# Four dense products as one chain of a hundred steps, and the degrees summed beside attention

### What is the reference?

```python
def reference(x, src, dst, ...):
    edge_index = jnp.stack([src, dst])            # 53125 edges, sorted by dst
    # attention over the graph: xp = x @ W, softmax over the edges of each node, + bias, relu
    x = x + _L0_gnn_ref(_layernorm(x, axis=-1), edge_index, ...)
    x = x + _L0_ffn_ref(_layernorm(x, axis=-1)[None], W_r, W_k, W_v, mu_r, mu_k)[0]
    x = x + _L1_gnn_ref(_layernorm(x, axis=-1), edge_index, L1_gnn_W, L1_gnn_b)
    # one of 8 experts, chosen by the kernel: x @ W[idx] + b[idx]
    x = x + _L1_ffn_ref(_layernorm(x, axis=-1)[None], ...)[0]
    return x

# inside _L0_ffn_ref: three products
    x_prev = jnp.concatenate([jnp.zeros((B, 1, C), x.dtype), x[:, :-1, :]], axis=1)
    xr = mu_r * x + (1.0 - mu_r) * x_prev
    xk = mu_k * x + (1.0 - mu_k) * x_prev
    r = jax.nn.sigmoid(jnp.einsum('btc,dc->btd', xr, W_r))
    k = jnp.einsum('btc,dc->btd', xk, W_k)
    k_act = jnp.square(jax.nn.relu(k))
    out = r * jnp.einsum('btc,dc->btd', k_act, W_v)

# inside _L1_gnn_ref: one product, then a propagation scaled by the degrees
    h = jnp.einsum('nd,od->no', x, W) + b
    deg = jnp.zeros((num_nodes,), dtype=h.dtype).at[row].add(1.0)
    deg_inv_sqrt = deg ** (-0.5)
    norm = deg_inv_sqrt[row] * deg_inv_sqrt[col]
    out = jax.ops.segment_sum(norm[:, None] * h[col], row, num_segments=num_nodes)
```

### What does the change do?

The stages `Mix`, `Value` and `GcnProject` become one stage, `mix_chain`, with no barrier inside. Its 100 steps are four passes of 25 tiles, in the order k, r, v, h. There are two sets of split weights; during the steps 2 to 16 of a pass one block of 128 rows of the next pass's weights is loaded, rounded and split in every second step. The raw weights have two buffers instead of three (`Mix`) or eight (`GcnProject`). A row tile is normalised once instead of twice: the normalised tile is copied, shifted by one row, from one place in SBUF to another by DMA, and it is stored in DRAM, where the r pass reads it again. The transposed rows have one PSUM buffer instead of two. GpSimd no longer mixes rows. The bias of the h product is multiplied by the scale of the degrees at the end, and the rows are scaled when they are normalised.

The counts are no longer loaded and summed in `Value`. In `gat`, VectorE adds the count rows of a tile, as 16-bit integers, at the first of its two visits (25 additions of 3125 columns); TensorE sums over the partitions after unit 96 of 100.

```diff
--- before.py
+++ after.py
...
 RUN_FIRST = [RUN_OF.index(r) for r in range(RUN_OF[-1] + 1)]
 
...
+        total = sb("total", [P, NODES], U16)
+        total_f = sb("total_f", [P, NODES], F32)
...
                 def load_counts(v):
                     g, b = VISITS[v]
                     reach(sp, weighted, 4 * (v - 2))
+                    reach(sp, total_made, sum(1 for n in NEW_VISITS if n <= v - 3))
                     if v == 0:
                         sp.wait_ge(compared, WINDOWS)
                         sp.wait_ge(rows_made, BANKS)
@@ -1232,6 +1255,29 @@
                     nc.vector.tensor_scalar(gone[:, :], cnt[:, v % 3, :], 0.0, MASKED, ALU.is_equal, ALU.mult
                                             ).then_inc(gone_made, 1)
 
+                def add_total(v):
+                    n = NEW_VISITS.index(v)
+                    if n == 0:
+                        nc.vector.tensor_copy(total[:, :], cnt[:, v % 3, :]).then_inc(total_made, 1)
+                        return
+                    dve.wait_ge(total_made, n)
+                    nc.vector.tensor_tensor(total[:, :], total[:, :], cnt[:, v % 3, :], ALU.add).then_inc(total_made, 1)
+
...
@@ -1300,11 +1348,17 @@
                         maximum(u + 3)
                     if u + 1 < UNITS:
                         weigh(u + 1)
+                    if u % 2 == 0 and u // 2 in NEW_VISITS:
+                        add_total(u // 2)
+                    degree_steps(u)
                     if u >= 1:
                         finish(u - 1)
                     if u + 2 < UNITS:
                         leaky(u + 2)
                 finish(UNITS - 1)
+                for u in range(UNITS, SUM_UNIT + 6):
+                    degree_steps(u)
+                dve.wait_ge(many_made, 1)
...
+                pool.wait_ge(consts_set, 2)
+                pool.wait_ge(degree_made, 1)
+                nc.gpsimd.tensor_tensor(dinv[:, :], degree[:, :], half[:, :], ALU.pow).then_inc(dinv_made, 1)
+                pool.wait_ge(dinv_made, 1)
...
-class Mix(Dense):
-
-    raw_bufs, ahead, out_bufs = 3, 1, 1
...
+                    if u == SUM_UNIT:
+                        pe.wait_ge(total_cast, 1)
+                        pe.wait_ge(consts_set, 2)
+                        for b in range(NB):
+                            last = nc.tensor.matmul(degrees[:, b, :], total_f[:, b * P:(b + 1) * P], ones[:, :],
+                                                    start=True, stop=True)
+                        last.then_inc(degrees_summed, 1)
+                    if u == SUM_UNIT + 3:
+                        pe.wait_ge(over_made, 1)
+                        nc.tensor.matmul(over_sums, ones[:, :], over[:, :], start=True, stop=True
+                                         ).then_inc(over_summed, 1)
...
+def mix_chain(nc, sem, ident, x1, wk, wr, wv, wg, mu_r, mu_k, bias, dinv, xn, k, r, x2, h):
...
+        w_hi = sb("w_hi", [128, 2, KC, D], F32R)
+        w_lo = sb("w_lo", [128, 2, KC, D], F32R)
+        w_raw = sb("w_raw", [128, 2, D], F32)
+        x_hi = sb("x_hi", [128, 2, KC, P], F32R)
+        x_lo = sb("x_lo", [128, 2, KC, P], F32R)
+        op = sb("op", [P, 2, D], F32)
+        xa = sb("xa", [P, 2, D], F32)
+        xb = sb("xb", [P, 2, D], F32)
+        xc = sb("xc", [P, 2, D], F32)
+        out_sb = sb("out", [P, 2, D], F32)
+        mu = sb("mu", [P, 2, D], F32)
...
+        flat = ctx.enter_context(nc.psum_tensor("chain_flat", [128, KC, 128], F32))
+        acc = ctx.enter_context(nc.psum_tensor("chain_acc", [128, 2, D], F32))
...
+        def weight_chunks(s):
+
+            p, t = split_step(s)
+            if p + 1 < PASSES and t >= 2 and t % 2 == 0 and t // 2 <= KC:
+                return [(p + 1) * KC + t // 2 - 1]
+            return []
...
+            @block.sync
+            def _(sp):
+                def load_w(g):
+                    p, c = divmod(g, KC)
+                    if g >= 2:
+                        sp.wait_ge(w_lo_made, g - 1)
+                    sp.dma_start(w_raw[:, g % 2, :], weights[p][c * 128:(c + 1) * 128, :]).then_inc(raw_in[g % 2], 16)
+
...
+                def shift(s):
+                    p, t = split_step(s)
+                    if p != K_PASS:
+                        return
+                    sp.wait_ge(normed, t + 1)
+                    if t == 0:
+                        sp.wait_ge(zero_made, 1)
+                    reach(sp, diff_made, t - 1)
+                    reach(sp, prepared, t - 1)
+                    sp.dma_start(xb[1:WIDE, s % 2, :], xa[0:WIDE - 1, s % 2, :]).then_inc(shifted[s % 2], 16)
+                    sp.dma_start(xb[WIDE:P, s % 2, :], xa[WIDE - 1:P - 1, s % 2, :]).then_inc(shifted[s % 2], 16)
+                    if t == 2:
+                        sp.wait_ge(zero_out, 16)
+                    if t >= 1:
+                        sp.dma_start(xb[0:1, s % 2, :], xa[P - 1:P, (s - 1) % 2, :]).then_inc(shifted[s % 2], 16)
+                    rows_dma(sp, xn[1 + t * P:1 + (t + 1) * P], xa[:, s % 2, :], xn_out[s % 2])
+
...
+                load_raw(0)
+                load_raw(1)
+                load_w(0)
+                rows_dma(sp, mu[:, 0, :], mu_k.partition_broadcast(P), mu_in[0])
+                load_w(1)
+                sp.wait_ge(zero_made, 1)
+                sp.dma_start(xn[0:1, :], xb[0:1, 0, :]).then_inc(zero_out, 16)
+                shift(0)
+                load_raw(2)
+                shift(1)
+                load_raw(3)
+                for g in range(2, 5):
+                    load_w(g)
+                shift(2)
+                load_raw(4)
+                for g in range(5, KC):
+                    load_w(g)
+                shift(3)
+                load_raw(5)
+                rows_dma(sp, mu[:, 1, :], mu_r.partition_broadcast(P), mu_in[1])
+                for s in range(STEPS):
+                    if s == R_PASS * NB:
+                        sp.wait_ge(prepared, NB)
+                        rows_dma(sp, mu[:, 0, :], bias.partition_broadcast(P), bias_in)
+                    if s + 3 < STEPS:
+                        load_pair(s + 3)
+                    if s + 2 < STEPS:
+                        load_op(s + 2)
+                        for g in weight_chunks(s + 2):
+                            load_w(g)
+                    if s >= 1:
+                        store(s - 1)
+                    if s + 4 < STEPS:
+                        shift(s + 4)
+                    if s + 6 < G_PASS * NB:
+                        load_raw(s + 6)
+                    if s + 4 >= G_PASS * NB:
+                        load_raw(s + 4)
+                    if s + 1 < STEPS:
+                        load_late(s + 1)
+                store(STEPS - 1)
+                for b in range(2):
+                    sp.wait_ge(out_sem[b], ROWS_SEM * (STEPS // 2))
...
+            @block.vector
+            def _(dve):
...
+                def normalise(s):
+                    if s >= STEPS or not norms(s // NB):
+                        return
+                    p, t = split_step(s)
+                    n = norm_no(s)
+                    b = n % 2
+                    if p == G_PASS:
+                        dve.wait_ge(scaled_made, t + 1)
+                        dve.wait_ge(flattened, s - 1)
+                        out, by = op, scaled[:, b, :]
+                    else:
+                        dve.wait_ge(rstd_made, n + 1)
+                        if t >= 2:
+                            dve.wait_ge(shifted[t % 2], shift_done(t - 2))
+                            dve.wait_ge(shifted[(t - 1) % 2], shift_done(t - 1))
+                            dve.wait_ge(xn_out[t % 2], ROWS_SEM * (t // 2))
+                            dve.wait_ge(diff_made, t - 1)
+                        out, by = xa, rstd[:, b, :]
+                    nc.vector.tensor_scalar(out[:, s % 2, :], xc[:, s % 2, :], moments[:, b, 0:1], by, ALU.subtract, ALU.mult
+                                            ).then_inc(normed, 1)
+
+                def mix(s):
+                    if s >= STEPS:
+                        return
+                    p, t = split_step(s)
+                    if p == K_PASS:
+                        dve.wait_ge(shifted[s % 2], shift_done(t))
+                    elif p == R_PASS:
+                        dve.wait_ge(xa_in[s % 2], ROWS_SEM * wide_loads(s))
+                        dve.wait_ge(xb_in[s % 2], ROWS_SEM * wide_loads(s))
+                    else:
+                        return
+                    reach(dve, prepared, s)
+                    nc.vector.tensor_tensor(part[:, :], xa[:, s % 2, :], xb[:, s % 2, :], ALU.subtract).then_inc(diff_made, 1)
+                    dve.wait_ge(diff_made, s + 1)
+                    if t == 0:
+                        dve.wait_ge(mu_in[p], ROWS_SEM)
+                    reach(dve, flattened, s - 1)
+                    nc.vector.tensor_tensor(op[:, s % 2, :], part[:, :], mu[:, p, :], ALU.mult).then_inc(share_made, 1)
...
```

(120 more changed lines are left out.)

439 lines of the change are left out of this document (235 added, 204 removed).

### What did one profiled run look like?

How to read it: one execution, slowest core, us unless ns; L and a number is a source line. 1 busy time by engine, 2 the same in 40 slices (tenths; PEclk the granted TensorE clock), 3 DMA queues, 4 the chain that set the end, 5 groups by cost and what they waited for, 6 DMA issues and landing times. The chain is left out here.

```text
span 4285.5 us, 52165 instructions
## 1 busy us (share of the span) xinstructions
PE 3890.9 (91%) x18567; PEld 3195.5 (75%) x18567; DVE 2581.2 (60%) x3763; ACT 1414.9 (33%) x1444; POOL 1564.6 (37%) x614
## 2 busy tenths in 40 slices
PE   5999599999999999995999996997996998997899
PEld 3667588887888888883888884886885776776787
DVE  6998687887887887865444443554443333333544
ACT  1111466665665666652222221001112222222100
POOL 0466798997988888202333330000000000000000
PEclk8999899999999999996999998998998998999999
DMA  8665645236254647544232326884224666764322
GB/s 246 100 70 64 120 79 98 50 70 119 43 98 79 124 89 139 128 89 137 83 91 78 91 70 181 237 237 133 86 86 106 116 109 133 118 111 96 105 85 68
DMA packets 518830, 467.12 MB, mean 109 GB/s; under 512 B 371741, under 2 KB 422043, under 8 KB 516647
## 3 DMA queue, kind: packets, MB, share of 16 engines
q1 hardware_dynamic: 341846, 463.66, 44.9%
q0 software_dynamic: 176800, 1.07, 4.8%
HBM read 341.14 MB, written 122.53 MB: 108 GB/s over the span
## 5 line engine op out<-in xcount | busy, mean ns | idle before, releaser
L1343 POOL DMA_INDIRECT counts<-gat_add,gat_cell x425 | 1306.6, 3074 | 431.3 <-issue 273.4
L1416 PE MATMUL gat_acc<-gat_xp,gat_flipped 125*125 125x257 f32 x5000 | 1231.3, 383 | 3.1 <-ACT gat_flipped L1001 2.1
L1416 PEld LDWEIGHTS gat_acc<-gat_xp,gat_flipped 125*125 125x125 f32 x5000 | 884.9, 190 | 109.0 <-ACT gat_flipped L1001 3.6
L1001 ACT ACTIVATE gat_flipped<-gat_turned 125x375 f32<-125x375 f32 (+1 forms) x800 | 372.8, 494 | 515.3 <-PE gat_turned L1404 515.3
L1404 PEld LDWEIGHTS gat_turned<-ident,gat_wt 125*125 125x125 f32 x2500 | 401.1, 190 | 148.9 <-DVE gat_wt L1263 57.7
L1404 PE MATMUL gat_turned<-ident,gat_wt 125*125 125x125 f32 x2500 | 408.0, 275 | 96.0 <-DVE gat_wt L1263 96.0
L1256 DVE SCALAR_TENSOR_TENSOR gat_wt<-gat_wt 125x3125 f32<-125x3125 f32 x100 | 341.5, 3415 | 112.0 <-ACT gat_wt L989 111.9
L444 POOL TENSOR_TENSOR exp_x_rstd<-exp_x_var,exp_x_minus_half 125x1 f32<-125x1 f32 x25 | 13.6, 542 | 987.4 <-DVE exp_x_var L426 987.4
L1845 PE MATMUL prop_acc<-prop_hh,prop_c_hi 125*125 125x512 f32 x1250 | 311.0, 405 | 67.1 <-ACT prop_hh L1785 55.7
L1263 DVE TENSOR_TENSOR gat_wt<-gat_wt,gat_cnt 125x1625 f32<-125x1625 f32 x200 | 347.7, 1780 | 6.5 <-ACT gat_wt L995 6.5
L1241 DVE CUSTOM_DVE_ANT_0 gat_wt<-gat_srow,gat_gone 125x3125 f32<-125x3125 f32 x100 | 341.1, 3411 | 7.6 <-DMA gat_srow<-score_rows 1.3
(11 more groups left out here) (209 smaller groups left out, 5754.2 us busy)
## 6 DMA issues: line engine op xcount, KB each, us to landing
gat_cnt<-counts SPq DMA_DIRECT2D x50, 683.6 KB
prop_cnt<-counts SPq DMA_DIRECT2D x50, 683.6 KB
gat_xp<-xp SPq DMA_DIRECT2D x15, 1456.0 KB
gat_xp<-xp SPq DMA_DIRECT2D x15, 1344.0 KB
gat_srow<-score_rows SPq DMA_DIRECT2D x14, 1367.2 KB
val_cnt<-counts SPq DMA_DIRECT2D x25, 683.6 KB
counts<-gat_eye SPq DMA_DIRECT2D x5, 2735.2 KB
gat_x<-in_x SPq DMA_DIRECT2D x25, 448.0 KB
```

Source lines behind the costliest of these rows:

```text
L1001: nc.scalar.activation(flipped[:, c % BUFS, 0:CHUNKS[c], :], turned[0:P, c % BUFS, 0:CHUNKS[c], 0:P], ACT.Copy).then_inc(chunk_flipped, 1)
L1343: nc.gpsimd.indirect_dma_start(counts, bass.IndirectOffsetOnAxis(cell[:, q:q + 1], 0), add[:, q:q + 1], None, compute_op=ALU.add).then_inc ...
L1416: last = nc.tensor.matmul(acc[0:P, j, 0:C + 1], flipped[:, c % BUFS, b - START[c], :], xps[j][:, b, :], start=(b == 0), stop=(b == NB - 1))
```

### How fast was the old version?

| | before |
|---|---|
| median of three runs | 4287.07 us |
| the profiled execution | 4287.29 us |
| its span in the trace | 4285.5 us |
| TensorE (PE) busy | 3890.9 us, 91% |
| VectorE (DVE) busy | 2581.2 us, 60% |
| ScalarE (ACT) busy | 1414.9 us, 33% |
| GpSimd (POOL) busy | 1564.6 us, 37% |
| mean granted TensorE clock | 0.95 of full speed |
| PE busy from 2800 to 2840 us (inside `Value`) | 40.00 us, 187 matmuls |
| PE busy from 1900 to 1940 us (`gat` ends) | 20.95 us, 112 matmuls |

### What was expected?

TensorE was taken to bound the replaced dense stages. 62 us of idle time, 10 for the clock and 12 at the start, less 10 in attention, made 74 us: 4213 us, between 4190 and 4250.

### Did it help?

New time over old: 0.9773, so faster.

The changed kernel takes 4192.16 us (median of 4 runs, 4186.62 to 4196.05), the kernel before 4289.38 us over the same runs (4282.19 to 4294.26). The ratio is 0.9773, with a 95% interval from 0.9758 to 0.9787: 97 us less. The profiled execution has a span of 4192.1 us, against 4285.5 us before, so the two traces have 93.4 us between them to explain.

A forecast was written before the change was run, and what follows sets the result against it.

The forecast's parts named there:

- The main cause: Between dense stages: TensorE idles while the next stage loads rows and weights; the chain should remove all of it, 62 us.
- The passes: Inside the dense passes: TensorE does the same 48 matmuls and 8 transposes per tile, so nothing is won.
- the step as 21 us: In the chain: shifted copy, split and mix of a tile each have a full step of 21 us, which looks ample.
- The size of the boundaries: Mix to Value and Value to GcnProject: 62 us idle, plus 10 us for low clock and slow matmuls after gaps.
- The start of the dense stages: At the start of Mix, two waits of 52.9 us: the first remains, the second goes; 12 us gained.
- The second wait: At the start of Mix: 22.5 us, from sixteen blocks of weights ahead of the second tile; it goes.
- the two raw buffers: At the chain's start: only two for the first eight weight blocks, so the first product waits about 10 us more.
- a risk for every step: In the chain: one of the in-order queues blocks; named as a second risk, without a size of its own.
- Attention: In attention: 25 new additions on VectorE, mostly hidden, delay new visits' first unit; 10 us lost, 30 possible.
- the two bounds of 0.98 and 3.4 us: One addition in attention: between a pass over 16-bit counts (0.98 us) and the old float32 addition (3.4 us).
- The strongest way to a slower kernel: VectorE bounds attention and shifting copies hold up each of 25 k-pass steps by 4 us: about 4300 us; slower 0.03.

The follow-up runs named there:

- the attention part alone: The kernel before with degrees summed in attention and no counts loaded in Value, the three dense stages kept: 4305.39 us against 4315.25 us, ratio 0.9984.

### Why was the prediction right, and where it was off?

The prediction was 4213 us, from 4190 to 4250, and faster with a chance of 0.93. The kernel took 4192.2 us, near the low end: 97 us were won where 74 had been summed, and 93.4 us lie between the two traces. The direction and the main mechanism were right. Two terms were mis-sized, and both errors point the same way: the boundaries gave 12 us more than forecast, and attention lost 1 us instead of 10. The second of these is in part luck.

**The main cause.** TensorE no longer stands still, and then runs at a low clock, where one dense product stage ended and the next began. From the last product of one stage to the first of the next took 58.5 us (into the v products) and 52.4 us (into the h products) before, and takes 15.0 and 12.0 us now: 83.9 us of the 93.4 us between the two traces. The prediction named this cause. With the dense stages left as they were and only the degrees moved into attention, the two boundaries came down by 17.7 us, so 66.2 us need the chain. In the chain, loading the weights of a pass only after the pass before had ended cost 70.6 us over three boundaries, 45.7 us of them waits and the rest matmuls at a low clock; loading only the first row tiles of one pass late cost 9.7 us. So weights ready ahead are worth more than twice as much as rows ready ahead. What the barrier alone costs was not measured; 6.4 us pass between the last eviction of Mix and the first load of Value.

**The passes.** The prediction said that nothing is won inside them, since TensorE is busy all the time. Right: the products are 12.0 us apart after and 11.9 to 12.0 us before, with half the normalising work in k and r, no mixing on GpSimd and other DMAs beside them. It also gave the step as 21 us, which is wrong. That is what the durations of 48 matmuls (about 0.4 us each) and 8 transposes (0.27 us) add up to, but these overlap: 187 instructions end in 40 us, so the 56 of a step take 12.0 us. The conclusion that VectorE and the queues have time enough held inside the passes: VectorE is busy 26 us of 40 in the k pass, 17 to 19 in the r pass and 11 to 16 in the v and h passes.

**The size of the boundaries.** 62 us of idle time and 10 us for the clock were forecast, 72 us together; 83.9 us were measured. TensorE's longest waits there, and the degree matmuls, in the kernel before (waits: us in total, times, longest; matmuls: busy us, mean ns of one, idle before):

```profile
PE gcnp_turned L358 <- DVE gcnp_xn L433: 26.7, 2, 14.5
PE val_turned L358 <- DMA val_k<-k: 20.6, 2, 11.0
PE val_acc L375 <- DVE val_w_lo L323: 17.5, 5, 9.8
...
L1608 PE MATMUL val_turned<-val_ones,val_total 125*125 125x2 f32 x50 | 8.2, 300 | 0.0
```

Beyond one product of 12.0 us each, the two boundaries cost 86.9 us (46.5 and 40.4), and the chain still has 3.0 us of that. TensorE was idle for 65.3 us of it (64.8 in the three rows above, 0.5 in a short one) and not 62: 2.9 us lay from 2640 to 2680 us, a window that the sum left out (37.07 us busy of 40). The degree matmuls, 8.2 us, stood between Value's last product and its end and count as busy, so a sum of idle time misses them. What is left, 13 us, is an estimate of what the low clock cost. The forecast had 10 us for it, from instruction counts that by themselves give about 6 us, since the 136 instructions of one window hold the 50 short degree matmuls. The Trainium skill says in "Perfetto Trace Analysis", section Identifying the Most-Contended Engine, that the busy share of matmuls is not a good measure of how close a kernel is to its roofline. This trace agrees: TensorE counts as busy for the 8.2 us of the last row above, whose 50 instructions have 2 columns each.

With the degrees moved and all else left, the boundaries came down by 10.5 and 7.2 us: the count tiles no longer load beside the first weights of Value, a contention that the prediction did not name, and the degree matmuls no longer stand at its end.

**The start of the dense stages.** 12 us were forecast, 8.1 us measured. The first wait stayed at 28.3 us where 30.4 us had been. The second wait went from 22.5 to 9.2 us, and was expected to go; the waits for weights grew from 6.6 to 16.1 us, near the 10 us that were expected, but mostly not for the reason given. The prediction blamed the two raw buffers. One wait of 11.2 us makes up most of it, and the load that ended it was issued 9.6 us after its raw buffer was free, behind the shifted copy of one tile and the row load of another in the same in-order queue. The prediction had named such a block as a risk for every step; it came at the start alone.

**Attention.** A loss of 10 us was forecast, for the 25 additions, and none for the degree matmuls, which were said only to move. Attention ended 1.1 us later in the trace. One addition takes 1.78 us, between the two bounds of 0.98 and 3.4 us that were given:

```profile
L1264 DVE TENSOR_TENSOR gat_total<-gat_total,gat_cnt x24: 1774/1777/1785, 524.1 to 1837.1; 125x3125 uint16<-125x3125 uint16 x24
```

Its float32 twin in the old Value took 3.41 us. The Trainium skill, "VectorE: DVE Perf Modes", section Mode 2×_1P, says that an addition of two tensors of packed 16-bit values gives two results in a cycle. The trace agrees: 1.78 us against 3.41 us, near half. The additions are 25 in 100 units of 14.2 us, not one in two units of 16 us, and VectorE was busy for 83% of the stretch from 520 to 1900 us, not for the 91.6% of the one window that the prediction took. So 43 us of additions came to 1400 us. Beside a kernel without them, VectorE waited 40 us less for ScalarE and attention ended 1 to 3 us later in single traces of one series: most of the additions hide, as the prediction said.

The degree matmuls are not free at their new place. TensorE does them near the end of attention:

```profile
L1493 PE MATMUL gat_sums_ps<-gat_ones,gat_total_f x50: 168/249/352, 1873.5 to 1879.4; 125*125 125x2 f32 x50
```

By the timeline they take 6.3 us, and the granted clock is 0.80 from 1875 to 1880 us, while they run, and 0.52 from 1880 to 1885 us, behind them. Against that, TensorE waited 89.8 us for weighted rows in attention where it had waited 96.0 us before. This is where luck comes in: such waits were 99.0 us when the changed kernel was run again, and the scatter of the kernel before was of the slower kind (median 3.02 us), that of the changed kernel of the faster (2.02 us). Two kernels that both had the slower scatter, the one before and the one with only the degrees moved, give about 11 us lost in attention (3 to 18 us), as an estimate. So the forecast of 10 us may have been about right in size, with the degree matmuls as the larger part and not the additions; no run prices it closer.

**The strongest way to a slower kernel**, VectorE as the bound of attention and 4 us for every shifted copy in the k pass, did not come about: the k products are 12.0 us apart like all others, with VectorE busy 26 us of 40 there.

### What carries over to other kernels?

Where one engine is busy all through every stage, look at the last product of a stage and the first of the next: the time between them, less one product, is what a chained stage can win. Measure it from eviction to eviction, not by idle time, since busy time at half the clock and small matmuls on the boundary hide in it. Of what is brought ahead, the weights come first: eight blocks of 512 KB have to be loaded, rounded and split before the first product can end, which cost 22 to 24.5 us when it was late, where late rows cost 9.7 us. And look at what an in-order queue holds ahead of a load: one block of weights came 9.6 us late with its buffer free.

### What did the runs show of the hardware?

The indirect DMAs of the scatter came at two speeds, in kernels whose scatter is the same: a median of 3.02 to 3.03 us in the kernel before, with the attention part alone and without the degrees, and of 2.02 to 2.14 us in the changed kernel (both traces), without the additions, and with weights or rows late. It goes neither with the additions nor with the chain, and its cause is open. It moved the end of the scatter by about 100 us (1648.5 against 1756.3 us with and without the degrees). Attention ended later with the slower scatter. Its last instruction in two kernels with the same attention code, the one with only the degrees moved (slower scatter) and the one with the rows of the v pass late (faster):

```profile
L1326 DVE SCALAR_TENSOR_TENSOR gat_x<-gat_sums,gat_xin x100: 424/425/428, 513.5 to 1957.0; 125x256 f32<-125x256 f32 x100
...
L1326 DVE SCALAR_TENSOR_TENSOR gat_x<-gat_sums,gat_xin x100: 425/425/426, 516.7 to 1942.7; 125x256 f32<-125x256 f32 x100
```

That is 14.3 us, and 7.2 us between the kernels without and with the degrees, far less than the 100 us of the scatter. These are single traces, and four runs of one kernel lie up to 27 us apart, so this is a lead and not a price.

TensorE's granted clock fell without any idle time, too. While the 50 degree matmuls of 2 columns ran in the kernel before, it was 0.96 from 2937 to 2940 us and 0.50 from 2940 to 2945 us, with TensorE busy for all of both stretches; in attention of the changed kernel it was 0.52 in the 5 us behind them, again with no gap.

The kernel before took 4289 us beside the first runs of the changed kernel, and 4315 and 4309 us beside the later ones; it has a trace of the first time only, so where its 20 to 26 us went is open. For the changed kernel the traces show it: the unaltered chain is as long as at first, to the tenth of a microsecond, and attention is longer, by 7.2 us in the repeated run. TensorE waits 99.0 to 113.9 us for weighted rows in all in the later kernels with a chain, instead of 89.8 us.
